# The low-half passes last, behind a wait of their own, in a three-pass fp32 tower and expert kernel

### Which function is being tuned?

```python
# tower, 6 layers
x = emb_table[source]
heads = einsum('bld,hkd->blhk', x, Wq[i]).reshape(Bx, L, Dm)
a1 = layernorm(heads @ Wo[i].T + x, ln1_w[i], ln1_b[i])
h = relu(a1 @ ff_w1[i].T + ff_b1[i])              # 256 -> 1024
x = layernorm(h @ ff_w2[i].T + ff_b2[i] + a1, ...) # 1024 -> 256
...
# attention over buckets of 32 tokens: h = h + attn(layernorm(h))
...
# one shared and 7 routed experts, top 2, at most 732 rows each
out = routed + silu(hn @ W1s) * (hn @ W3s) @ W2s
ye = einsum('ecf,efd->ecd', silu(xe @ W1) * (xe @ W3), W2)
```

### What does the change do?

In the tower's `up` and `down` and in the experts' `down`, the passes that read the low half of the activations move behind all the others of the chunk. The wait for that low half moves with them. The first chunk of `up` gains one wait: it starts on the high half's semaphore and waits for the split later. In the experts' `down`, all tiles' first two passes come before the third pass of any tile.

```diff
--- before.py
+++ after.py
@@ -352,22 +352,28 @@
 
         def up(s, b, par, m):
             if m == 0:
-                pe.wait_ge(a_split, s + 1)
+                pe.wait_ge(a_hi_done, s + 1)
             if not (isinstance(s, int) and s == 0 and m < 2):
                 pe.wait_ge(h_hi_ready, s * FC + (m - 1))
             for kc in range(DC):
-                mm = passes(ps_h[:, m % 2, :], (w1(w_hi, par, kc, m), w1(w_lo, par, kc, m)),
-                            (a_hi[:, b, kc, :], a_lo[:, b, kc, :]), kc == 0, kc == DC - 1)
+                pe.matmul(ps_h[:, m % 2, :], w1(w_hi, par, kc, m), a_hi[:, b, kc, :], start=(kc == 0), stop=False)
+                pe.matmul(ps_h[:, m % 2, :], w1(w_lo, par, kc, m), a_hi[:, b, kc, :], start=False, stop=False)
+            if m == 0:
+                pe.wait_ge(a_split, s + 1)
+            for kc in range(DC):
+                mm = pe.matmul(ps_h[:, m % 2, :], w1(w_hi, par, kc, m), a_lo[:, b, kc, :], start=False, stop=(kc == DC - 1))
             mm.then_inc(ff1_done, 1)
 
         def down(s, par, k):
             if k == 0 and not (isinstance(s, int) and s == 0):
                 pe.wait_ge(u2_ready, s)
             pe.wait_ge(h_hi_ready, s * FC + (k + 1))
+            for oc in range(DC):
+                pe.matmul(ps_y[:, oc, :], w2(w_hi, par, k, oc), h_hi[:, k, :], start=(k == 0), stop=False)
+                pe.matmul(ps_y[:, oc, :], w2(w_lo, par, k, oc), h_hi[:, k, :], start=False, stop=False)
             pe.wait_ge(h_lo_ready, s * FC + (k + 1))
             for oc in range(DC):
-                mm = passes(ps_y[:, oc, :], (w2(w_hi, par, k, oc), w2(w_lo, par, k, oc)),
-                            (h_hi[:, k, :], h_lo[:, k, :]), k == 0, k == FC - 1)
+                mm = pe.matmul(ps_y[:, oc, :], w2(w_hi, par, k, oc), h_lo[:, k, :], start=False, stop=(k == FC - 1))
             if k == FC - 1:
                 mm.then_inc(ff2_done, 1)
 
@@ -1631,7 +1637,6 @@
         def down(j, b, e, m):
             k = j * FC + m
             pe.wait_ge(g_hi_ready, k + 1)
-            pe.wait_ge(g_lo_ready, k + 1)
             if m == 0:
                 if is_first(j):
                     pe.wait_ge(feat_ready, NG)
@@ -1643,11 +1648,18 @@
                     pe.wait_ge(y_read, j)
                 else:
                     pe.wait_ge(y_read, e * ET + JS)
-            for t in range(GT if e is None else ET):
-                n = P if t < ET - 1 else LAST_ROWS
-                g = [x[:, m % 2, t * P:t * P + n] for x in (g_hi, g_lo)]
-                mm = passes(ps[0:n, y_bank(j, b, e) + t // 2, (t % 2) * D:(t % 2 + 1) * D], g, (w2(w_hi, m), w2(w_lo, m)),
-                            m == 0 and t % 2 == 0, m == FC - 1, True)
+            tiles = [(t, P if t < ET - 1 else LAST_ROWS) for t in range(GT if e is None else ET)]
+
+            def y_of(t, n):
+                return ps[0:n, y_bank(j, b, e) + t // 2, (t % 2) * D:(t % 2 + 1) * D]
+
+            for t, n in tiles:
+                first = g_hi[:, m % 2, t * P:t * P + n]
+                pe.matmul(y_of(t, n), first, w2(w_hi, m), start=(m == 0 and t % 2 == 0), stop=False, skip_group_check=True)
+                pe.matmul(y_of(t, n), first, w2(w_lo, m), start=False, stop=False, skip_group_check=True)
+            pe.wait_ge(g_lo_ready, k + 1)
+            for t, n in tiles:
+                mm = pe.matmul(y_of(t, n), g_lo[:, m % 2, t * P:t * P + n], w2(w_hi, m), start=False, stop=(m == FC - 1), skip_group_check=True)
             mm.then_inc(down_done, 1)
 
         def turn(e, q):
```

### What did one profiled run look like?

How to read it: one execution, slowest core, us unless ns; L and a number is a source line. 1 busy time by engine, 2 the same in 40 slices (tenths; PEclk the granted TensorE clock), 3 DMA queues, 4 the chain that set the end, 5 groups by cost and what they waited for, 6 DMA issues and landing times. The chain is left out here.

```text
span 3147.7 us, 58737 instructions
## 1 busy us (share of the span) xinstructions
PE 2915.4 (93%) x21972; PEld 2535.7 (81%) x21972; DVE 1845.7 (59%) x3429; ACT 1593.1 (51%) x2709; POOL 443.5 (14%) x326
## 2 busy tenths in 40 slices
PE   5999999999999999996899995989996999999997
PEld 4788888888888888885777875878785888899997
DVE  3566566665666666664876676577676533355552
ACT  1565565555656556564455553545553423355452
POOL 4000000000000000002111010011101243235453
PEclk7999999999999999998999997999998699999998
DMA  7100000000000000000000000000000211234341
GB/s 164 49 10 10 11 10 7 10 10 11 10 7 10 10 10 10 7 7 14 9 9 15 7 14 8 2 17 8 15 7 20 92 35 33 37 97 95 92 91 25
DMA packets 55478, 86.85 MB, mean 28 GB/s; under 512 B 8839, under 2 KB 35310, under 8 KB 55368
## 3 DMA queue, kind: packets, MB, share of 16 engines
q1 hardware_dynamic: 32816, 62.31, 6.5%
q0 software_dynamic: 16560, 16.89, 3.9%
q10 hardware_dynamic: 5992, 6.12, 0.6%
HBM read 62.30 MB, written 28.27 MB: 29 GB/s over the span
## 5 line engine op out<-in xcount | busy, mean ns | idle before, releaser
L252 ACT ACTIVATE t_h<-t_ps_h,t_b 128x512 f32<-128x512 f32 x384 | 266.7, 694 | 420.6 <-issue 352.5
L496 DVE TENSOR_TENSOR t_h_lo<-t_h,t_h_hi 128x512 fp32r<-128x512 f32 x384 | 264.9, 690 | 250.4 <-ACT t_h_hi L253 250.4
L318 PE MATMUL t_ps_h<-t_a_hi,t_w_hi 128*128 128x512 f32 x768 | 313.8, 409 | 13.0 <-ACT t_h_hi L253 11.3
L318 PE MATMUL t_ps_y<-t_h_hi,t_w_hi 128*128 128x512 f32 x768 | 303.0, 395 | 5.2 <-DVE t_h_lo L496 3.4
L320 PE MATMUL t_ps_y<-t_h_hi,t_w_lo 128*128 128x512 f32 x768 | 300.9, 392 | 0.0
L319 PE MATMUL t_ps_h<-t_a_lo,t_w_hi 128*128 128x512 f32 x768 | 300.6, 391 | 0.0
L320 PE MATMUL t_ps_h<-t_a_hi,t_w_lo 128*128 128x512 f32 x768 | 299.9, 391 | 0.0
L319 PE MATMUL t_ps_y<-t_h_lo,t_w_hi 128*128 128x512 f32 x768 | 299.2, 390 | 0.0
L253 ACT ACTIVATE t_h_hi<-t_ps_h,t_b 128x512 fp32r<-128x512 f32 x384 | 265.6, 692 | 0.0
L1602 PE MATMUL e_ps<-e_f_hi,e_w_hi 128*128 (+2 forms) x704 | 252.2, 358 | 0.0
L1604 PE MATMUL e_ps<-e_f_hi,e_w_lo 128*128 (+2 forms) x704 | 249.4, 354 | 0.0
(11 more groups left out here) (256 smaller groups left out, 6897.9 us busy)
## 6 DMA issues: line engine op xcount, KB each, us to landing
e_w_stage<-in_we SPq DMA_DIRECT2D x64, 384.0 KB, 3.1
t_w_stage<-in_wf SPq DMA_DIRECT2D x56, 256.0 KB, 2.6
a_w_stage<-in_wa SPq DMA_DIRECT2D x17, 512.0 KB, 3.5
rows_for<-t_fill ACTq DMA_DIRECT2D x5, 910.0 KB
e_xr<-rows_for SPq DMA_DIRECT2D x7, 650.0 KB
out<-e_ht SPq DMA_DIRECT2D x8, 512.0 KB, 3.2
out<-e_yo POOLq DMA_DIRECT2D x8, 512.0 KB
t_a<-in_wqo SPq DMA_DIRECT2D x6, 512.0 KB, 6.1
```

The lines of the kernel that those rows point to most:

```text
L252: act.activation(h32[:, m % 2, :], ps_h[:, m % 2, :], ACT.Relu, bias=b1[:, l, m:m + 1])
L318: pe.matmul(out, lhs[0], rhs[0], start=start, stop=False)
L496: dve.tensor_tensor(h_lo[:, m, :], h32[:, m % 2, :], h_hi[:, m, :].bitcast(F32), ALU.subtract).then_inc(h_lo_ready, 1)
```

### What were the times without the change?

| | |
|---|---|
| time, median of 3 | 3147.74 us (3143.38 to 3155.01) |
| the profiled execution, and its span | 3149.48 us, 3147.7 us |
| mean granted TensorE clock | 0.962 |
| TensorE matmuls busy | 2915.4 us, 93% of the span, 21972 instructions |
| TensorE weight loads busy | 2535.7 us, 81%, 21972 instructions |
| VectorE busy | 1845.7 us, 59% |
| ScalarE busy | 1593.1 us, 51% |

### What was predicted before the run?

TensorE was taken to bound the kernel where the change acts. Terms 3.4 + 0.9 + 1.3 = 5.6 us, up to 1.7 more, some kept, taken as 4 us: 3147.7 - 4 = 3144 us, range 3130 to 3160 us.

### Faster or slower?

The kernel now needs 0.51% less time.

| | before | after |
|---|---|---|
| time, median of 7 | 3149.62 us (3143.38 to 3155.75) | 3134.87 us (3129.11 to 3138.26) |
| ratio, 95% interval | | 0.9949 (0.9935 to 0.9963) |
| span of the profiled execution | 3147.7 us | 3136.5 us |
| mean granted TensorE clock | 0.962 | 0.963 |

The changed kernel is faster by 14.75 us at the medians, 0.51% by the ratio, with 0.5% inside the interval. The forecast was 4 us.

What follows compares the result with a forecast made beforehand.

Steps and rivals of the forecast that it cites:

- That pre-met waits cost nothing and only real standing time can be won: Tower stream: passes keep an even 0.23 us step across met waits, so only time TensorE really stood still counts.
- That TensorE waited 3.4 us in all for the hidden layer's low half, 16 times: Tower's down product: waits for t_h_lo, 16 times of 0.2 us, 3.4 us in all, would be removed.
- That a step of 0.31 us instead of 0.23 us after a stop would go with the wait, worth 1.3 us: Tower's down product: the slower restart may go with some of the 16 waits, 16 x 0.08 = 1.3 us.
- That the wait for the low half of the up product's input is worth 1.7 us at most, and the experts' wait 0.9 us: Up product: at most 13.0 - 11.3 = 1.7 us idle for t_a_lo; experts' down product: one e_g_lo wait, 0.9 us.
- That the 11.3 us of the up product are waits for the high half and stay: Tower's up product: 11.3 us waited for t_h_hi, mostly one wait of 8.6 us, which the change keeps first.
- That the wait for the high half, just before, might keep some of the gain: Where low-half waits go, the high-half wait just before still stands and keeps some of the 5.6 us; no separate size.
- That a wait in the middle of a chunk might keep the next weight load back, 0.08 us each, 31 us in all: Tower's down product: each of 384 chunks pays a 0.08 us restart, 31 us, time about 3178 us; no separate chance.
- The sum: Whole kernel: 3.4 + 0.9 + 1.3 = 5.6 us removed, up to 1.7 us more, some kept; 4 us taken.
- the forecast's classes: Whole kernel's time: faster by over 0.5% chance 0.06, within 0.5% 0.85, slower by over 0.5% 0.09.

### Why was the prediction right in direction and short in size?

The main cause: the tower makes its hidden layer in 48 slots (6 layers x 8 groups of tokens) of eight chunks each, and before the change TensorE stood at the eighth chunk of the tower's down product, in every one of the 44 slots whose starts were compared, until VectorE had made the chunk's low half (what is left of the float32 value after its rounded high half), 0.36 us in the mean. With the reordering in that chunk alone the kernel took 3133.24 us against 3147.48 us, ratio 0.9950 (0.9933 to 0.9968), as much as the whole change (0.9949).

- **That pre-met waits cost nothing and only real standing time can be won: right.** With the passes reordered everywhere but all waits put back at the head of the chunks, the ratio to the kernel before was 0.9995 (0.9986 to 1.0005). The order of the passes, and with it that of the weight loads and PSUM targets, carries no gain by itself that could be told from none.
- **That TensorE waited 3.4 us in all for the hidden layer's low half, 16 times: this is the step that failed.** It took the idle time that the profile lists before the chunk's first pass for the whole wait. The term was about 17 us: from the start of the eight transposes that stand ahead of the chunk to the chunk's first pass it took 1.148 us in the mean before and 0.793 us after, and over the 47 slots that have these transposes 47 x 0.355 = 16.7 us. The idle time counts from the modelled end of the transposes, 1.04 us after their start, though the next matmul could follow after 0.79 us, as it did in the kernel before behind two other groups of eight transposes in each slot; that hides 0.25 us of each wait. 16 of the 47 waits were long enough to be listed, with 0.2 us each; the others not at all. The waits of the weight loads had all 47, with 14.9 us in all, in the profile before the change, put down to no engine; after it that row is gone. The Trainium skill, in "Perfetto Trace Analysis", section "Tensor Engine Instruction (MATMUL, LD_WEIGHTS)", says that the end of a TensorE instruction is computed from its size and not observed. This case's trace agrees so far as the recorded length is not the step: in the tower's stream a 512-column pass is recorded as 0.39 us long, and the next one starts 0.23 us after its start.
- **That a step of 0.31 us instead of 0.23 us after a stop would go with the wait, worth 1.3 us: wrong.** After the change no wait is left there, and the step from the start of the chunk's first pass to the next start is still 0.31 us (605.81 to 606.12). It goes with the turn from transposes to passes: in the kernel before, too, a pass that follows eight transposes and finds its waits met has it (601.41 to 601.72). So nothing of it is won here. A stop in the stream without transposes is another case: behind the wait of the third `up` of each slot for a high half, which the change leaves, the next step is 0.34 us.
- **That the wait for the low half of the up product's input is worth 1.7 us at most, and the experts' wait 0.9 us: no gain from them was measured.** With the up product and the experts' down product changed and the tower's down product left, the ratio was 0.9994 (0.9983 to 1.0006), which leaves room for about 5 us.
- **That the 11.3 us of the up product are waits for the high half and stay: right, but read too small in the same way.** The step into the third `up` of each slot was 0.48 us before and after, against 0.23 us in the stream, and only 17 of these 48 waits are listed.
- **That the wait for the high half, just before, might keep some of the gain: it kept none.** In one slot of the changed kernel the high half of the eighth chunk was done 0.44 us before the first pass that needs it, the low half 0.72 us before its own, and the step from the transposes was the same 0.79 us as behind the transposes where no pass is held up.
- **That a wait in the middle of a chunk might keep the next weight load back, 0.08 us each, 31 us in all: it did not.** In the changed kernel the step into the first low-half pass is 0.23 us (606.59 to 606.82; 0.23 us too in the mean of all 384 chunks), the even step of the stream.
- **The sum.** Of 16.7 us, 0.06 us per slot, 47 x 0.06 = 2.8 us, is given back in the same slots, so that a slot fell from 28.107 to 27.811 us, 13.9 us over 47. Two thirds of that give-back come with the down chunks after the transposes, which take 1.38 us instead of 1.36 us wherever the up product has the new order; why they do is open. The measured 14.75 us agrees with 13.9 us within its interval, about 12 to 20 us (0.37% to 0.65% of 3149.62 us). The predicted 4 us lay below it. The predicted range of 3130 to 3160 us held the measured 3134.87 us by its width and not by its reasoning: it reached 17.7 us below the 3147.7 us before, while the terms of the sum came to 5.6 + 1.7 = 7.3 us at most. The outcome also lies on the border of the forecast's classes: within 0.5% had a chance of 0.85 and faster by over 0.5% one of 0.06, and the measured 0.51% has the border inside its interval.

### What carries over to other kernels?

To find how long TensorE waits in a stream of matmuls, compare the step from start to start with the same step where nothing waits; the idle time listed for a matmul is only what goes beyond the modelled end of the matmul before, and many short waits can vanish in it. The idle time of the weight loads came closer here (14.9 us listed, against 16.7 us by the steps), so read it beside; that the gain, 14.75 us, lies so near to 14.9 us is in part chance, since something is given back elsewhere. A stretch in the same trace where nothing waits, such as the same transposes at another place in the loop, gives the step to compare with before anything is changed. Then look for the one place in the loop where the producer is latest (here the last chunk, behind four normalisations on ScalarE), since one reordered chunk can be worth the whole change. Placing the passes that need the later operand behind those that need only the earlier one hides such a wait without more work on any engine, as long as the earlier passes last longer than the gap between the two operands (here 606.82 - 605.81 = 1.01 us against 606.10 - 605.37 = 0.73 us).

### What did the runs show of the hardware?

A repeated wait of 0.36 us in the mean on TensorE was listed as 0.2 us in 16 slots and as nothing in the other 31 in the rows of the matmuls, because eight pipelined transposes are recorded as 1.04 us though the next matmul can start 0.79 us after the first of them starts. The first pass after such transposes has a step of 0.31 us to the next one, against 0.23 us in the stream, whether TensorE had waited or not; behind a wait with no transposes before it the step was 0.34 us. A met wait in the middle of six passes costs nothing that shows: the step across it is 0.23 us.
